# A state-space layer between two feed-forward layers: part of the sum over states moves from VectorE to ScalarE and accumulating DMA

### What does this kernel compute?

```python
# feed-forward, first and last layer (added with a factor 0.5)
xr = mu_r * x + (1 - mu_r) * x_prev          # x_prev: the token before
xk = mu_k * x + (1 - mu_k) * x_prev
out = sigmoid(xr @ W_r.T) * (square(relu(xk @ W_k.T)) @ W_v.T)

# state space, the layer between (16 states)
dt_r, B, C = split(x @ x_proj_w.T + x_proj_b)
dt = softplus(dt_r @ dt_proj_w.T + dt_proj_b)
dA = exp(dt * A)                             # per channel and state
dBX = (dt * x) * B
h[t] = dA[t] * h[t-1] + dBX[t]               # a scan over tokens
out = einsum('bldn,bln->bld', h, C)          # the sum over states
```

### Which lines change?

For states 0 to 14, two of the four token tiles (tiles 2 and 3) are no longer summed by VectorE. ScalarE multiplies the turned tile by C into a new buffer `weighed`, and GpSimd issues one DMA for each state that adds both tiles to `xs`, five states later. State 15 is summed by VectorE in all four tiles, for tiles 2 and 3 after the last of those DMAs has landed. The V matmul is one plain float32 product, so the high and low parts and the operations that make them are gone; softplus is one ScalarE function. `h` and `dbx` are three deep, and turns and sums come later in the timetable. The B rows are loaded for one state at a time (`BG`).

```diff
-BG = 2
+BG = 1
+H_DEEP = 3
+DBX_DEEP = 3
+W_DEEP = 2
-SUM_LATER = 4
+SUM_LATER = 6
+WEIGH_LATER = 7
+LAST_LATER = 1
+LANDING = 5
-PE_STEPS = {"T": 1, "Z": 1, "K": DG, "R": DG, "V": 3 * DG, "P": DG, "C": 1, "D": 1}
-ACT_STEPS = {"T": 2, "Z": 1, "K": 3, "R": 1, "V": 0, "P": 2, "C": 1, "D": 2}
+PE_STEPS = {"T": 1, "Z": 1, "K": DG, "R": DG, "V": DG, "P": DG, "C": 1, "D": 1}
+ACT_STEPS = {"T": 2, "Z": 1, "K": 2, "R": 1, "V": 0, "P": 2, "C": 1, "D": 1}
+def on_vector(m, q):
+    return m == N - 1 or q % 2 == 0
+def tile_of(m, q):
+    return q if m == N - 1 else (0, 2, 1, 3)[q]
...
-        dbx = sb("dbx", [P, 2, DG, T])
-        h = sb("h", [P, 2, DG, T])
+        dbx = sb("dbx", [P, DBX_DEEP, DG, T])
+        h = sb("h", [P, H_DEEP, DG, T])
+        weighed = sb("weighed", [P, W_DEEP, 2, D])
...
-            def step_sizes(it, j):
-                for g in range(DG):
-                    pool.wait_ge(log_done, after(DG * j + g + 1))
-                    pool.tensor_tensor(dt[:, j % 2, g], dt[:, j % 2, g], relu[:, g], ALU.add).then_inc(
-                        dt_ready, 1)
-            def split_key(it, j, which, k):
-                pool.wait_ge(rounded, after(DG * ffn_number(KIND[which], j) + k + 1))
-                pool.tensor_tensor(key_low[:, k].bitcast(F32R), relu[:, k], key_high[:, k], ALU.subtract).then_inc(
-                    key_split, 1)
+            def accumulate(j, m):
+                k = (N - 1) * j + m
+                pool.wait_ge(weighed_done, 2 * (k + 1))
+                if k > 0:
+                    pool.wait_ge(landed, 16 * k)
+                pool.dma_start(xs[:, j % RING, 2:4], weighed[:, k % W_DEEP], accum_op=ALU.add).then_inc(landed, 16)
             def body(it):
                 for slot in range(N):
+                    j, m = divmod(N * (it.i - 1) + slot - LANDING, N)
+                    if 0 <= j < chunks and m < N - 2:
+                        accumulate(j, m)
                     if it.has(1):
                         drive(it, it.i - 1, slot)
+                    j, m = divmod(N * (it.i - 1) + slot - LANDING + 1, N)
+                    if 0 <= j < chunks and m == N - 2:
+                        accumulate(j, m)
...
-                elif what == "D" and step == 0:
-                    act.activation(dt[:, j % 2, k], src, ACT.Abs)
                 elif what == "D":
-                    act.activation(relu[:, k], src, ACT.Relu).then_inc(free, 1)
+                    act.activation(dt[:, j % 2, k], src, ACT.Softplus).then_inc(free, 1)
+            def weigh(it, j, m, q):
+                k, t = (N - 1) * j + m, tile_of(m, q)
+                if m == 0 and q == 1:
+                    act.wait_ge(*read_through(it, j, "C", 0))
+                act.wait_ge(h_turned, N * TT * j + TT * m + q + 1)
+                if k >= W_DEEP:
+                    act.wait_ge(landed, 16 * (k - W_DEEP + 1))
+                act.activation(weighed[:, k % W_DEEP, t - 2], h_tok[:, q % 2], ACT.Copy,
+                               scale=bc_tok[:, j % 2, t, N + m:N + m + 1]).then_inc(weighed_done, 1)
...
-            def exponential(it, j, g):
-                act.wait_ge(*read_through(it, j, "D", g))
-                act.activation(dt[:, j % 2, g], dt[:, j % 2, g], ACT.Exp, scale=-1.0).then_inc(exp_done, 1)
-            def logarithms(it, j):
-                for g in range(DG):
-                    act.wait_ge(exp_done, after(DG * j + g + 1))
-                    act.activation(dt[:, j % 2, g], dt[:, j % 2, g], ACT.Ln, bias=1.0).then_inc(log_done, 1)
...
-                    return ((key_low if part == 1 else key_high)[:, c, cols].bitcast(F32R),
-                            (w_v_low if part == 2 else w_v_high)[:, c].bitcast(F32R))
+                    return key[:, c, cols], w_v[:, c]
```

More of the change, by code:

```diff
@@ L6 @@
 F32 = mybir.dt.float32
-F32R = mybir.dt.float32r
 ALU = mybir.AluOpType
@@ L25 @@
 AHEAD = 1
-SUM_LATER = 4
+SUM_LATER = 6
+WEIGH_LATER = 7
+LAST_LATER = 1
+LANDING = 5
+SUMS = 2 * (N - 1) + TT
+WEIGHED = 2 * (N - 1)
 PHASES = 4 * N
@@ L31, in some @@
     return [(piece, k, lag) for k in ks]
-ORDER = (some("K1", 0, 3) + some("R1", 0, 0, 1, 2, 3)
+ORDER = (some("K1", 0, 0, 1, 2, 3) + some("R1", 0, 0, 1, 2, 3)
          + some("T2", 2, 0) + some("V1", 0, 0) + some("T2", 2, 1) + some("V1", 0, 1) + some("T2", 2, 2)
@@ L44, with sums_before, sum_phase @@
          + some("T1", -1, 0) + some("V2", 2, 0) + some("T1", -1, 1) + some("V2", 2, 1)
-         + some("T1", -1, 2) + some("V2", 2, 2) + some("T1", -1, 3) + some("V2", 2, 3)
-         + some("K1", -1, 0, 1, 2))
-PE_COST = {"T": 0.8, "Z": 0.5, "C": 0.3, "V": 0.25}
-PE_STEPS = {"T": 1, "Z": 1, "K": DG, "R": DG, "V": 3 * DG, "P": DG, "C": 1, "D": 1}
-ACT_STEPS = {"T": 2, "Z": 1, "K": 3, "R": 1, "V": 0, "P": 2, "C": 1, "D": 2}
-LATER = dict(T=0, Z=1, K=1, R=1, V=0, P=1, C=0, D=0, mix=1)
-LOGARITHMS = 4
-STATS_SLOT = 9
+         + some("T1", -1, 2) + some("V2", 2, 2) + some("T1", -1, 3) + some("V2", 2, 3))
+PE_COST = {"T": 0.8, "Z": 0.5, "C": 0.3}
+PE_STEPS = {"T": 1, "Z": 1, "K": DG, "R": DG, "V": DG, "P": DG, "C": 1, "D": 1}
+ACT_STEPS = {"T": 2, "Z": 1, "K": 2, "R": 1, "V": 0, "P": 2, "C": 1, "D": 1}
+LATER = dict(T=0, Z=1, K=1, R=1, V=0, P=1, C=0, D=1, mix=1)
+STATS_SLOT = 10
 KIND = {"1": 0, "2": 1, "Z": 2}
 LAGS = range(-1, 4)
+def on_vector(m, q):
+    return m == N - 1 or q % 2 == 0
+def tile_of(m, q):
+    return q if m == N - 1 else (0, 2, 1, 3)[q]
+def sums_before(m, q):
+    return 2 * m + (q if m == N - 1 else (q + 1) // 2)
+def sum_phase(m, q):
+    return 4 * m + q + SUM_LATER + (LAST_LATER if m == N - 1 and q >= 2 else 0)
+SUM_UNITS = [(m, q) for m in range(N) for q in range(TT) if on_vector(m, q)]
+WEIGHED_UNITS = [(m, q) for m in range(N) for q in range(TT) if not on_vector(m, q)]
 def timetable():
@@ L68, in timetable @@
     pool = [[] for _ in range(N)]
-    begun_at, filled_at, read_at, split_at, normed_at = {}, {}, {}, {}, {}
+    begun_at, filled_at, read_at, normed_at = {}, {}, {}, {}
     steps = [(lag, p, k, s) for p, k, lag in ORDER for s in range(PE_STEPS[p[0]])]
@@ L94, in timetable @@
         read_at[p, k] = at
[L95 to L102, removed]
     for p, k in in_turn:
@@ L109, in timetable @@
             read_at[p, k] = give_pool(at, "A" + p[1], k)
-    for kind, at in (("2", 2 * PHASES + SUM_LATER), ("Z", read_at["V1", TT - 1] + 1), ("1", -PHASES + 4 * STATS_SLOT)):
+    for kind, at in (("2", 2 * PHASES + SUM_LATER + LAST_LATER), ("Z", read_at["V1", TT - 1] + 1), ("1", -PHASES + 4 * STATS_SLOT)):
         for s in range(TT + 1):
@@ L118, in timetable, with check_order @@
         normed_at[kind] = at
-    check_order(begun_at, filled_at, read_at, split_at, normed_at)
+    check_order(begun_at, filled_at, read_at, normed_at)
     return pe, act, dve, pool
-def check_order(begun_at, filled_at, read_at, split_at, normed_at):
+def check_order(begun_at, filled_at, read_at, normed_at):
     for piece in ("T1", "T2", "Z"):
@@ L132, in check_order @@
         assert begun_at["K" + which, 0] > max(read_at["T" + which, g] for g in range(DG)), ("K", which)
-        assert begun_at["V" + which, 0] > max(split_at["K" + which, g] for g in range(DG)), ("V", which)
+        assert begun_at["V" + which, 0] > max(read_at["K" + which, g] for g in range(DG)), ("V", which)
     assert begun_at["P", 0] > max(read_at["Z", g] for g in range(DG))
@@ L186, in macaron_kernel @@
         w_k = sb("w_k", [P, DG, D])
-        w_v_high = sb("w_v_high", [P, DG, D])
-        w_v_low = sb("w_v_low", [P, DG, D])
+        w_v = sb("w_v", [P, DG, D])
         w_x = sb("w_x", [P, DG, PROJ])
@@ L206, in macaron_kernel @@
         carry = sb("carry", [P, 2, 2, DG])
-        relu = sb("relu", [P, DG, T])
-        key_high = sb("key_high", [P, DG, T])
-        key_low = sb("key_low", [P, DG, T])
+        key = sb("key", [P, DG, T])
         gate = sb("gate", [P, TT, D])
@@ L218, in macaron_kernel @@
         b_all = sb("b_all", [P, 2, BG, T])
-        dbx = sb("dbx", [P, 2, DG, T])
-        h = sb("h", [P, 2, DG, T])
-        w_v_raw = h[:, 0]
+        dbx = sb("dbx", [P, DBX_DEEP, DG, T])
+        h = sb("h", [P, H_DEEP, DG, T])
+        weighed = sb("weighed", [P, W_DEEP, 2, D])
         state = sb("state", [P, N, DG])
@@ L234, in macaron_kernel @@
         consts = sem("consts")
-        v_scaled = sem("v_scaled")
-        v_high = sem("v_high")
         a_exp = sem("a_exp")
@@ L250, in macaron_kernel @@
         squared = sem("squared")
-        rounded = sem("rounded")
-        key_split = sem("key_split")
         x_added = sem("x_added")
-        exp_done = sem("exp_done")
-        log_done = sem("log_done")
-        dt_ready = sem("dt_ready")
         u_ready = sem("u_ready")
@@ L263, in macaron_kernel @@
         summed = sem("summed")
+        weighed_done = sem("weighed_done")
+        landed = sem("landed")
         def after(value):
@@ L307, in _ @@
             for dst, src in ((eye[:], ident), (mu[:, 0], mu_r), (mu[:, 1], mu_k), (b_x[:], xp_b),
```

(124 more changed lines are left out.)

### Where does the old version spend its time?

The page is one execution under the profiler, slowest core; times in us unless marked ns, Lnnn a source line. Parts: engine busy times, 40 slices in busy tenths (PEclk is TensorE's granted clock), DMA queues, the critical chain, the costliest instruction groups (busy, mean ns, idle before and its releaser), DMA issues. The chain is left out here.

```text
span 4670.9 us, 53883 instructions
## 1 busy us (share of the span) xinstructions
PE 4037.4 (86%) x17664; PEld 2493.5 (53%) x17664; DVE 4481.1 (96%) x5729; ACT 2974.2 (64%) x4899; POOL 3508.6 (75%) x2188
## 2 busy tenths in 40 slices
PE   5788988988998888988988988988988988988866
PEld 3455555555555555555555555555555555555544
DVE  1899999999999999999999999999999999999995
ACT  3566766666766666766666766666766666766653
POOL 2777777787887777887787877777877777877773
PEclk8799999999999999999999999999999999999978
DMA  1011110111110111110111110111110111110110
GB/s 67 28 41 46 50 48 30 50 49 47 51 51 28 50 46 50 50 50 29 50 46 50 50 46 33 50 46 50 51 46 32 50 46 51 50 46 33 41 41 23
DMA packets 73304, 209.42 MB, mean 45 GB/s; under 512 B 6273, under 2 KB 6529, under 8 KB 72642
## 3 DMA queue, kind: packets, MB, share of 16 engines
q1 hardware_dynamic: 73026, 205.98, 12.7%
HBM read 171.35 MB, written 34.60 MB: 44 GB/s over the span
## 5 line engine op out<-in xcount | busy, mean ns | idle before, releaser
L434 POOL TENSOR_TENSOR dbx<-u,b_all 128x2048 f32<-128x2048 f32 x512 | 2332.8, 4556 | 0.1
L471 ACT ACTIVATE dec<-dt,neg_a 128x512 f32<-128x512 f32 x2048 | 1416.8, 692 | 1394.8 <-DVE h L602 1373.3
L602 DVE TENSOR_TENSOR_SCAN h<-dec,state,dbx 128x512 f32<-128x512 f32 x1536 | 1957.4, 1274 | 5.8 <-POOL dbx L434 5.0
L703 PEld LDWEIGHTS h_tok<-eye,h 128*128 128x128 f32 x8192 | 1013.0, 144 | 1415.4 <-DVE h L602 644.7
L703 PE MATMUL h_tok<-eye,h 128*128 128x128 f32 x8192 | 1293.7, 282 | 472.6 <-DVE h L602 401.1
L618 DVE SCALAR_TENSOR_TENSOR xs<-h_tok,bc_tok,xs 128x512 f32<-128x512 f32 x2048 | 1493.0, 729 | 10.7 <-PE h_tok L703 10.0
L753 PE MATMUL ring<-mixed,w_k 128*128 128x512 f32 x2048 | 1007.1, 606 | 39.2 <-DVE mixed L652 39.2
L753 PE MATMUL ring<-w_r,mixed 128*128 128x512 f32 x2048 | 993.6, 594 | 0.0
L602 DVE TENSOR_TENSOR_SCAN h<-dec,dbx 128x512 f32<-128x512 f32 x512 | 621.7, 1215 | 14.3 <-ACT dec L471 12.6
L392 POOL TENSOR_TENSOR xs<-xs,gated 128x512 f32<-128x512 f32 x256 | 326.9, 1283 | 333.6 <-DVE gated L666 330.4
L753 PEld LDWEIGHTS ring<-mixed,w_k 128*128 128x128 f32 x2048 | 351.7, 195 | 261.8 <-issue 259.1
(11 more groups left out here) (54 smaller groups left out, 3017.3 us busy)
## 6 DMA issues: line engine op xcount, KB each, us to landing
b_all<-scratch_b SPq DMA_DIRECT2D x256, 512.0 KB, 3.7
xs<-in_x SPq DMA_DIRECT2D x32, 1024.0 KB, 5.3
out_y<-xs SPq DMA_DIRECT2D x32, 1024.0 KB, 5.4
w_k<-in_wk_t SPq DMA_DIRECT2D x1, 1024.0 KB
w_r<-in_wr_t SPq DMA_DIRECT2D x1, 1024.0 KB
h<-in_wv_t SPq DMA_DIRECT2D x1, 1024.0 KB
scratch_b<-bc_t SPq DMA_DIRECT2D x64, 16.0 KB
w_x<-in_xp_t SPq DMA_DIRECT2D x1, 192.0 KB
```

The lines of the kernel that those rows point to most:

```text
L434: pool.tensor_tensor(dbx[:, n % 2], u[:], b_n, ALU.mult).then_inc(dbx_ready, 1)
L471: act.activation(dec[:, unit % 2], dt[:, j % 2, g], ACT.Exp, scale=neg_a[:, g, n:n + 1]).then_inc(dec_ready, 1)
L602: dve.tensor_tensor_scan(h[:, n % 2, g], dec[:, unit % 2], dbx[:, n % 2, g], 0.0 if j % PER_BATCH == 0 else state[:, n, g:g + 1], ALU.mult ...
L703: ins = pe.transpose(h_tok[:, unit % 2, g * P:(g + 1) * P], h[:, m % 2, g, t * P:(t + 1) * P], eye[:])
```

### How fast was the old version?

| | before |
|---|---|
| time, median of 3 (range) | 4674.96 us (4674.61 to 4677.0) |
| time of the profiled execution | 4672.72 us |
| its span in the trace | 4670.9 us |
| VectorE (DVE) busy | 4481.1 us (96%) |
| TensorE (PE) busy | 4037.4 us (86%) |
| GpSimd (POOL) busy | 3508.6 us (75%) |
| ScalarE (ACT) busy | 2974.2 us (64%) |
| mean granted TensorE clock | 0.965 |

### What happened to the run time?

The kernel now needs 23.4% more time.

The changed kernel takes 5767.72 us (median of 4, 5762.87 to 5774.82) against 4675.0 us before: a ratio of 1.2338, 95% interval 1.2316 to 1.2359, 1093 us slower. Its profiled execution has a span of 5767.7 us and a mean granted TensorE clock of 0.895 (0.965 before).

The account below looks back on a forecast made before the run. The prediction took VectorE to stay the limit: about 3867 us of work with 190 us of idle, 4060 us, plus 160 us for scans held by function switches and 50 us for tighter waits, 4270 us; range 4090 to 4500.

Parts of the forecast that it names:

- VectorE gets 614 us shorter: VectorE's sums: 30 of 64 a chunk leave it, 960 x 0.64 = 614 us, so it needs about 3867 us.
- If it stays the limit with today's 190 us of idle: VectorE over the whole kernel: still the limit, with 190 us of idle as before, giving 4060 us.
- 50 us for tighter waits: Waits with TensorE: they get tighter, which adds 50 us to the time.
- ScalarE was put below 3500 us: ScalarE's total, with scaled reads of PSUM and function switches added and some operations gone: stays below 3500 us.
- GpSimd's transfers had 1.77 us each: GpSimd's 15 accumulating transfers a chunk: 26.5 us a chunk is left for their issue, 1.77 us each.
- GpSimd as the way to be slower: Issues on GpSimd: at 3.5 us each it needs 4698 us and the kernel takes 4890 us; chance of slower 0.11.
- 160 us for scans held by the Softplus switches: ScalarE's decay factors, in two banks only: bursts of function switches hold the scans, 5 us a chunk, 160 us.
- eight loads of a function set a chunk: ScalarE's four Softplus between Exps: may take eight switches of 1.283 us a chunk, about two before, 246 us more.
- Plain V shortens TensorE: The V matmuls on TensorE: the plain ones make it shorter, no size given, as it isn't on the path.

### Why was the prediction wrong?

The prediction was 4270 us and faster; measured are 5768 us and slower. The main cause: the accumulating transfer of a state is issued five states later, in GpSimd's order, and the scaled tiles have only two buffers, so ScalarE stood still for 976 us until transfers landed, with the decay factors for the scans behind it. Issuing the transfers one state earlier, and nothing else, gave 4917.7 us and left 31.5 us of idle time before the scaled tiles, 0.3 us of it for a landing; a third buffer alone left 30.7 us and gave 5144.3 us. With all sums back on VectorE the rest of the change took 4833.1 us.

- **VectorE gets 614 us shorter: right in direction and roughly in size.** Its busy time fell from 4481.1 to 3947.4 us, 534 us. The work did leave the limiting engine.
- **"If it stays the limit with today's 190 us of idle", plus 50 us for tighter waits: the step that failed.** VectorE's idle time rose to 1820 us. The prediction asked whether each engine's total fits under VectorE's, and all did: ScalarE was put below 3500 us and took 3361, GpSimd's transfers had 1.77 us each and took 0.92. What it left out is the loop that the change closes. Before, no engine waited for a DMA that GpSimd issues. Now ScalarE does, in the same instruction stream that feeds VectorE's scans; GpSimd issues in order, behind additions and small operations that wait for VectorE. In one stretch GpSimd's wait of 13.4 us for VectorE put off an issue, ScalarE waited 7.05 us for its landing, and VectorE 4.17 us for ScalarE. Over the span, 817 of the 976 us passed behind the issue, while the transfer landed (4.8 us in the median): it was on its way, but had been started too late. The diff had the numbers to test it: a tile of state m+2 needs the landing of state m and has its place in ScalarE's slot of state m+4 (7 phases later, four to a slot), but that transfer has its place on GpSimd at the start of the slot of state m+5.
- **GpSimd as the way to be slower: right engine, wrong mechanism.** The price of an issue was its condition (3.5 us each); it is 0.92 us, and GpSimd is busy only 60%. Its order, not its load, did the harm. With each issue moved ahead of its waits for VectorE in the slot before, ScalarE's wait fell from 976 to 285 us and the kernel to 5271.7 us. The 285 us that stayed passed while transfers landed; with the issues one state earlier, which puts them ahead of one more `dbx` operation, they were gone too.
- **160 us for scans held by the Softplus switches: the mechanism was right, the size in part luck.** The prediction had eight loads of a function set a chunk, 246 us more of ScalarE's time, of which 160 us reach the scans. The loads went from 64 to 188 in the loop, 5.9 a chunk, 159 us more. With all sums on VectorE the scans wait 156.1 us for decay factors, 145 us of it around such loads, and that kernel, which has the rest of the change too, is 160 us slower than before: fewer loads, but nearly all of their time shows. With the transfers one state earlier, leaving Softplus out saved 279 us (4917.7 to 4639.2), more than 160: VectorE's wait for decay factors fell from 331.0 to 129.5 us, and its wait for turned tiles from 248.2 to 194.5 us.
- **Plain V shortens TensorE: wrong, without weight.** The three float32r products took 336.7 + 336.4 + 320.6 = 994 us; the plain one takes 1095.9 us at a granted clock of 0.895, and 1009.3 us at 0.974 with all sums on VectorE. It saves operations of ScalarE and GpSimd, not of TensorE.

With the transfers one state earlier and Softplus left out the kernel took 4639.2 us, still above the predicted 4270. VectorE was idle for 730 us there, where the prediction had 190 us and 210 us for switches and waits; what is left is mainly the wait for the last transfer of a chunk before the sums of state 15 (220 us), the turned tiles (194 us) and the decay factors (130 us). So the 50 us for tighter waits were too few as well, and the wait for the last transfer stood in no term. Whether these can be taken away too wasn't tried.

### What carries over to other kernels?

When work moves to an engine or a DMA that was idle, don't stop at the sums of busy time: follow each new buffer once around, from who fills it to who frees it, and count in steps of the schedule when it is freed and when it is wanted again. An in-order engine that issues a transfer delays it by every wait that stands ahead of the issue, and the landing comes on top; if the consumer of that transfer feeds the engine waited for, the waits close into a loop that no busy share shows. A deeper buffer hides a late issue only until the next place that needs its result (446.6 us for the last transfer with three buffers); an earlier issue helped at both places (31.5 us before the scaled tiles, 218.4 us for the last transfer).

### What did the runs show of the hardware?

An accumulating transfer of 512 KB within SBUF costs GpSimd 0.92 us to issue and lands 4.8 us (median) after the issue, where the load of 512 KB of B rows took 3.7 us before. The Trainium skill, DMA: Bandwidth & Descriptors (section SWDGE vs HWDGE vs iDMA), states that accumulating in a DMA can be had from GpSimd alone; so by that rule the issue can't simply move to a queue that waits for nothing. No run here tried another engine. The `dbx` operation on GpSimd takes 4.80 us on average with the transfers, 4.56 us before and 4.54 us in the changed kernel with all sums back on VectorE, which has no such transfers.

In the stretch below a switch of function set on ScalarE costs its load and hardly more. The changed kernel around one Softplus:
```profile
2500.97 0.70 ACT L473 ACTIVATE dec<-dt,neg_a 128x512 f32<-128x512 f32 x1
2501.69 1.28 ACT L534 ACT_TABLE_LOAD   x1
2502.99 0.60 ACT L534 ACTIVATE dt<-ring 128x512 f32<-128x512 f32 x1
2503.61 1.28 ACT L473 ACT_TABLE_LOAD   x1
2504.90 0.69 ACT L473 ACTIVATE dec<-dt,neg_a 128x512 f32<-128x512 f32 x1
```
From the end of the Exp (2501.67) to the start of the Softplus (2502.99) pass 1.32 us. The Trainium skill, ScalarE: Activation LUTs (section What ACT_TABLE_LOAD costs), gives 1283 ns for the load and a drain of about 1380 ns on top, 2.66 us for a switch; the load agrees, the drain isn't seen here. The loads of the changed kernel's loop, ahead of the Softplus and of the Exp behind it:
```profile
L534 ACT ACT_TABLE_LOAD x94 | 120.6, 1283 | 1.7
L473 ACT ACT_TABLE_LOAD x94 | 120.6, 1283 | 1.8
```
